# Second attention in eight pairs: reordering its first and last stages on three engines

## The edit

VectorE now rotates pair 1 as well as pair 0; its softplus of pair 2 stands behind the score operations of pair 0. TensorE gets 14 identity products after the first attention's last output projection, 8 and 4 (from 6 and 5) in the next two steps, and 14, 14 and 18 before the output products of the last three steps. The sums of the third norm over tiles 0 to 11 are taken one step earlier, and the rows are normed in runs of four, between the last pair's own operations. TensorE transposes run 0 ahead of the last output product and runs 1 and 2 behind it; ScalarE copies run 2 after the second part of the norm.

```diff
--- before.py
+++ after.py
@@ -367,7 +367,7 @@
                 g.tensor_tensor(TT[:, n % 2, :, 1, 0:16], MC[:, :, 0, :], MS[:, :, 1, :], ALU.subtract).then_inc(b["rot"], 1)
                 g.tensor_tensor(TT[:, n % 2, :, 1, 16:32], MS[:, :, 0, :], MC[:, :, 1, :], ALU.add).then_inc(b["rot"], 1)
             for n in range(PAIRS):
-                if n >= 1:
+                if n >= 2:
                     rotated(n)
                 blocks(n)
             def gather(t):
@@ -529,9 +529,10 @@
                 if n == PAIRS - 1:
                     root_inverse(a, AT_3, 3, 0, LATE)
                 if n == PAIRS:
-                    for m in range(3):
+                    for m in range(2):
                         copied(m)
             root_inverse(a, AT_3B, 4, LATE, T)
+            copied(2)
             copied(3)
             a.wait_ge(in_moe, 16 * 3)
             a.wait_ge(c["totals"], 1)
@@ -686,16 +687,18 @@
                     v.wait_ge(b["ms"], n)
                 v.scalar_tensor_tensor(out=SPL[:, :, :, :].rearrange("p g a d -> p g (a d)"), in0=LG[:, :, :], scalar=LINEAR,
                                        in1=qkv[:, :, 1, :], op0=ALU.min, op1=ALU.max).then_inc(b["sp"], 1)
-            def rotate_first():
-                v.wait_ge(b["sp"], 1)
+            def rotate_first(n):
+                v.wait_ge(b["sp"], n + 1)
                 halves = SPL[:, :, :, :].rearrange("p g a d -> p (g a) d")
                 full = [128, 36, 16]
+                if n >= 1:
+                    v.wait_ge(b["rot"], 2 * n)
                 v.tensor_tensor(MC[:, :, :, :].rearrange("p g a d -> p (g a) d"), halves, bc(cosT[:, :].unsqueeze(1), full), ALU.mult).then_inc(b["mc"], 1)
                 v.tensor_tensor(MS[:, :, :, :].rearrange("p g a d -> p (g a) d"), halves, bc(sinT[:, :].unsqueeze(1), full), ALU.mult).then_inc(b["ms"], 1)
-                v.wait_ge(b["mc"], 1)
-                v.wait_ge(b["ms"], 1)
-                v.tensor_tensor(TT[:, 0, :, 1, 0:16], MC[:, :, 0, :], MS[:, :, 1, :], ALU.subtract).then_inc(b["rot"], 1)
-                v.tensor_tensor(TT[:, 0, :, 1, 16:32], MS[:, :, 0, :], MC[:, :, 1, :], ALU.add).then_inc(b["rot"], 1)
+                v.wait_ge(b["mc"], n + 1)
+                v.wait_ge(b["ms"], n + 1)
+                v.tensor_tensor(TT[:, n, :, 1, 0:16], MC[:, :, 0, :], MS[:, :, 1, :], ALU.subtract).then_inc(b["rot"], 1)
+                v.tensor_tensor(TT[:, n, :, 1, 16:32], MS[:, :, 0, :], MC[:, :, 1, :], ALU.add).then_inc(b["rot"], 1)
             def normalise(n):
                 v.wait_ge(b["pv"], n + 1)
                 v.reciprocal(inv[:, :, :, :], weighted[:, :, :, 128:132]).then_inc(b["inv"], 1)
@@ -736,32 +739,38 @@
             def normalise_x2(first, last):
                 for t in range(first, last):
                     v.tensor_scalar(xe[:, t, :], X[:, t, :], mean[:, t:t + 1], rstd[:, t:t + 1], ALU.subtract, ALU.mult).then_inc(c["xe"], 1)
-            for n in range(-2, PAIRS + 1):
+            for n in range(-2, PAIRS):
                 if 0 <= n - 1:
                     normalise(n - 1)
-                if n + 2 < PAIRS:
+                if n + 2 < PAIRS and n != 0:
                     softplus(n + 2)
-                if n == -2:
-                    rotate_first()
-                if n == PAIRS - 1:
-                    v.wait_ge(x2_stats, LATE)
-                    norm_sums(v, AT_3, 0, LATE)
+                if n < 0:
+                    rotate_first(n + 2)
                 if n == 1:
                     shifts(2, EARLY, T)
-                if 0 <= n < PAIRS:
+                if 0 <= n:
                     turn_scores(n)
                     centred_scores(n)
+                if n == 0:
+                    softplus(2)
                 if 0 <= n - 1:
                     turn_sums(n - 1)
-                if 0 <= n < PAIRS:
+                if 0 <= n:
                     turn_probs(n)
                 if 0 <= n - 1:
                     residual2(n - 1)
-                if n == PAIRS - 1:
-                    v.wait_ge(rstd_ready, 4)
-                    normalise_x2(0, LATE)
+                if n == PAIRS - 2:
+                    v.wait_ge(x2_stats, LATE)
+                    norm_sums(v, AT_3, 0, LATE)
+            v.wait_ge(rstd_ready, 4)
+            normalise_x2(0, 4)
+            normalise(PAIRS - 1)
+            turn_sums(PAIRS - 1)
+            normalise_x2(4, 8)
+            residual2(PAIRS - 1)
             v.wait_ge(x2_stats, T)
             norm_sums(v, AT_3B, LATE, T)
+            normalise_x2(8, LATE)
             v.wait_ge(rstd_ready, 5)
             normalise_x2(LATE, T)
             n = [0]
@@ -1077,10 +1086,10 @@
             turn_normed(0)
             weigh(B - 1, 3)
             turn_inverses(B - 1, 3)
-            for n in range(-3, PAIRS + 1):
+            for n in range(-3, PAIRS):
                 if n == -1:
                     t.wait_ge(x1_ready, T)
-                if 0 <= n < PAIRS:
+                if 0 <= n:
                     latent_scores(n)
                 if n == PAIRS - 1:
                     keep_busy(6, 0)
@@ -1088,25 +1097,30 @@
                     turn_queries(n + 1, 0)
                     turn_keys(n + 1)
                     turn_queries(n + 1, 1)
-                if 0 <= n + 3 < PAIRS:
+                if n + 3 < PAIRS:
                     queries_and_keys(n + 3)
+                if 0 < n + 4 < PAIRS:
+                    turn_normed(n + 4)
                 if n == -3:
                     project_out(T - 1)
-                if 0 < n + 4 < PAIRS:
-                    turn_normed(n + 4)
+                    keep_busy(14, 4)
                 if n == -2:
-                    keep_busy(6, 4)
+                    keep_busy(8, 4)
                 if n == -1:
-                    keep_busy(5, 5)
-                if 0 <= n - 1 < PAIRS - 1:
+                    keep_busy(4, 5)
+                if n + 3 >= PAIRS:
+                    t.wait_ge(b["on"], n)
+                    t.wait_ge(b["keys"], min(n + 2, PAIRS))
+                    keep_busy(18 if n == PAIRS - 1 else 14, 6)
+                if 0 <= n - 1:
                     latent_out(n - 1)
-                if 0 <= n < PAIRS:
+                if 0 <= n:
                     weigh_compressed(n)
-                if n == PAIRS:
-                    for m in range(3):
-                        turn_rows_of(m)
-                    keep_busy(3, 0)
-                    latent_out(n - 1)
+            turn_rows_of(0)
+            keep_busy(3, 0)
+            latent_out(PAIRS - 1)
+            turn_rows_of(1)
+            turn_rows_of(2)
             def route(n):
                 t.wait_ge(c["xeT"], n + 1)
                 for m in range(4 * n, 4 * n + 4):
```

## What the kernel has to compute

```python
x = x + xattn(ctx, ctx, layernorm(x))
x = x + attn(layernorm(x))            # the second attention
x = x + ffn(layernorm(x))             # the third norm, then router and experts

def attn(x):
    c_kv = x @ W_dkv
    c_q = x @ W_dq
    query_c = (c_q @ W_uq); query_r = pope(c_q @ W_qr, angles)
    key_c = c_kv @ W_uk;    key_r = pope(x @ W_kr, angles)
    scores = (query_c . key_c + query_r . key_r) * scale
    out = softmax(scores) @ (c_kv @ W_uv)
    return out @ W_out

def pope(x, angles):                  # softplus, then a rotation of two halves
    mu1, mu2 = split(softplus(x), 2)
    return concat([mu1 * cos - mu2 * sin, mu1 * sin + mu2 * cos])

def ffn(x):
    logits = x @ w_router.T; topw, topi = top_k(softmax(logits), 2)
    ...
```

## The kernel as it stood

| what | before |
| --- | --- |
| median of 3 executions | 449.22 us (443.7 to 449.9) |
| the profiled execution, its time | 448.15 us |
| the profiled execution, its span | 446.3 us |
| TensorE products, busy | 396.1 us (89%) |
| TensorE weight loads, busy | 315.7 us (71%) |
| VectorE, busy | 316.9 us (71%) |
| ScalarE, busy | 313.1 us (70%) |
| GpSimd, busy | 236.9 us (53%) |
| mean granted TensorE clock | 0.959 |

### One profiled run, no edit

One profiled execution on the slowest core, in us unless ns is written; L12 is line 12 of the kernel. 1 busy time (PEld: TensorE's weight loads), 2 busy tenths in 40 slices (PEclk: granted clock), 3 DMA queues, 4 the chain that ended last, 5 costly groups with the idle time before them and its releaser, 6 DMA issues. The chain is left out here.

```text
span 446.3 us, 13896 instructions
## 1 busy us (share of the span) xinstructions
PE 396.1 (89%) x4062; PEld 315.7 (71%) x4062; DVE 316.9 (71%) x935; ACT 313.1 (70%) x892; POOL 236.9 (53%) x449
## 2 busy tenths in 40 slices
PE   2989999999999999999995888986987999999930
PEld 2466777777777777777764666665777999999930
DVE  5567887888878878788784358978767455555636
ACT  4468888898888889888886487743114777777524
POOL 0735656556566566565632277781002777776530
PEclk9999999999999999999999699989959999999995
DMA  6224333331233111111000000000100221111026
GB/s 177 66 81 146 102 88 90 98 88 51 84 88 101 35 36 47 35 47 36 24 3 0 1 1 0 3 1 1 70 26 12 55 56 54 54 49 49 32 73 239
DMA packets 21201, 25.67 MB, mean 58 GB/s; under 512 B 4464, under 2 KB 17712, under 8 KB 21040
## 3 DMA queue, kind: packets, MB, share of 16 engines
q1 hardware_dynamic: 18688, 21.04, 16.1%
q0 software_dynamic: 2048, 4.20, 3.1%
q10 hardware_dynamic: 432, 0.02, 0.1%
HBM read 21.05 MB, written 4.19 MB: 57 GB/s over the span
## 5 line engine op out<-in xcount | busy, mean ns | idle before, releaser
L430 ACT ACTIVATE PR<-PS,nmax 128x257 f32<-128x257 f32 x256 | 118.2, 475 | 25.4 <-DVE nmax L618 25.3
L618 DVE TENSOR_REDUCE nmax<-PS 128x1 f32<-128x257 f32 x256 | 91.0, 418 | 36.6 <-PE PS L940 36.6
L947 PE MATMUL PS<-I,PR 128*128 128x128 f32 x512 | 66.4, 273 | 0.0
L1151 PE MATMUL PS<-XGT,GU 128*128 (+1 forms) x468 | 58.8, 275 | 0.0
L947 PEld LDWEIGHTS PS<-I,PR 128*128 128x128 f32 x512 | 58.0, 141 | 0.3 <-issue 0.3
L378 POOL DMA_INDIRECT XG<-x_table,IDX x32 | 30.8, 963 | 47.8 <-DVE IDX L839 38.3
L306 POOL TENSOR_TENSOR O<-OM 128x64 f32<-128x64 f32 x64 | 20.5, 321 | 66.9 <-DVE OM L638 66.9
L1151 PEld LDWEIGHTS PS<-XGT,GU 128*128 128x128 f32 x468 | 55.4, 192 | 0.2 <-issue 0.2
L430 ACT ACTIVATION_READ_ACCUMULATOR PR<-PS,nmax 128x1 f32 x256 | 52.0, 203 | 0.0
L940 PE MATMUL PS<-KV,QM 32*128 32x257 f32 x512 | 45.8, 427 | 1.9 <-ACT PR L430 1.2
L301 POOL TENSOR_TENSOR CR<-CR,CL 128x256 f32<-128x256 f32 x64 | 39.3, 616 | 10.2 <-DMA CR<-ctxT 10.2
(11 more groups left out here) (192 smaller groups left out, 759.3 us busy)
## 6 DMA issues: line engine op xcount, KB each, us to landing
CR<-ctxT SPq DMA_DIRECT2D x64, 128.0 KB, 2.1
WE<-w_experts SPq DMA_DIRECT2D x8, 576.0 KB, 3.8
Y<-y_table SPq DMA_DIRECT2D x4, 512.0 KB, 5.1
NAMES<-lanes SPq DMA_DIRECT2D x1, 1288.0 KB, 6.2
X<-x SPq DMA_DIRECT2D x4, 256.0 KB, 4.5
x_table<-xe SPq DMA_DIRECT2D x4, 256.0 KB, 2.4
out<-X SPq DMA_DIRECT2D x4, 256.0 KB, 2.3
XG<-x_table,IDX POOLq DMA_INDIRECT x32, 2.6
```

The costliest lines, as they stand in the source:

```text
L430: a.activation(PR[:, j % 2, gr, 0:S], src, ACT.Exp, bias=bias, accum_out=rsum[:, j % 2, gr:gr + 1]).then_inc(exped, 1)
L618: v.tensor_reduce(nmax[:, gr:gr + 1], bank[gr][:, 0:S], AX.X, ALU.max, negate=True).then_inc(max_ready, 1)
L947: ins = t.transpose(bank[4 + ch][:, 128 * gr:128 * gr + 128], PR[:, j % 2, gr, KC * ch:KC * ch + KC], I128[:, :])
L1151: ins = t.matmul(bank[bk][:, 128 * n:128 * n + 128], GU[:, s % WRING, half + 128 * n:half + 128 * n + 128], XGT[:, bass.ds(tile_of(s, own) ...
```

## On the chip

Change in run time: +0.94%.

The changed kernel took 451.91 us (median of 7 executions, 450.87 to 453.41) against 448.24 us for the kernel before (7 executions, 443.7 to 449.9). The ratio is 1.0094, with a 95% interval of 1.005 to 1.0138: it is slower by about 4 us, clear of the noise, though less than 2%. The profiled execution took 451.93 us with a span of 450.1 us, 3.8 us more than the span before.

What follows compares the result with a forecast made beforehand. TensorE's instruction order was taken to set the pace, with VectorE's turns between its products and half clock lengthening the work. Terms -2.2 + 0.6 + 0.7 + 0.8 - 0.9 gave about -1.0 us: 448.2 us, range 444.3 to 450.8.

Steps and rivals of the forecast that it cites:

- The start: Before pair 1's projection: new identity products fill a 3.23 us wait, so it keeps full clock, saving about 2.2 us.
- the 0.6 us: At the start: pair 2's softplus, now behind three score operations of about 0.7 us each, gives 0.6 us back.
- The last three steps: Before the output products: identity products overfill the waits, clock given back pays at first and third; net cost about 0.7 us.
- the middle wait's cost: Middle of the last three output products: its wait already kept full clock, so overfilling it costs about 1.9 us.
- The 0.7 us: Net cost forecast for the identity products ahead of the last three output products, all three waits together.
- a better clock behind them may give back 0.9 us: Behind the 24 router passes at the end: a better TensorE clock may save 0.9 us.
- the router's new place: After the last output product: 24 formerly hidden router passes, 2.74 us, make the choice of experts start about 0.8 us later.
- its way to a slower kernel: Wait for tiles 8 to 11 drops the clock, router passes double, the start's gain is eaten by its own filler: 451.5 us.

Runs made afterwards that it cites:

- run 2: Not a follow-up run: tiles 8 to 11 of the third norm, one of the groups of four tiles in which its rows are normed.

## Looking back

### Why the prediction was wrong

The forecast was 448.2 us, about 1 us faster than the 449.22 us then known for the kernel before, with a range to 450.8 us. Measured were 451.91 us, and 451.29 us in a second series, 0.9% slower than before both times. Times below are from one profiled execution of each kernel, counted from the last output projection of the first attention, unless they are given as the kernel's time.

**Main cause.** Two things outweigh a real early gain. First, the third norm's rows of tiles 8 to 11 (run 2) are transposed only behind the last output product. TensorE waits 1.76 us for them, its clock falls to half, and the 24 router passes, hidden and 2.74 us long before, take 5.09 us while VectorE waits 4.39 us. All three profiles in which this wait was left empty (1.75 to 1.76 us) show it (5.09, 5.09 and 5.13 us). From pair 6's residual to the choice of experts the new order costs 2.85 us; with the old order put back that stretch was 2.86 us shorter, and with 8 identity products in that wait and nothing else changed it was 2.33 us shorter. Second, the identity products ahead of the output products of the last three steps run on after the sums for these products are ready. They cost 2.10 us against the kernel before, and with them removed pair 6's residual came 3.64 us earlier. With the wait filled and these products removed the kernel took 446.01 us against 451.29 us on the same chip, and was 0.4% faster than before (ratio 0.996, 0.9926 to 0.9994). That the two together turn the loss round is shown by time; the share of each is shown by traces only.

**The start: right, and larger.** The prediction gave 2.2 us for the projection of pair 1 at full clock and took 0.6 us back for the softplus of pair 2, which now stands behind the score operations of pair 0. The projection took 2.29 us instead of 4.39 us. It also started 0.55 us earlier, since pair 1's rows are now turned ahead of the output projection, which the prediction did not count. The projection of pair 2 led by 3.19 us, and that of pair 3, which waits for the later softplus, by 2.30 us, so the 0.6 us were 0.89 us. The scores of pair 5 led by 2.52 us, where 1.6 us was forecast. The kernel before with only the new start had the same 2.52 us. No run separates what the rotation of pair 1 on VectorE gives.

**The last three steps: right mechanism, mis-sized sum.** The prediction set the middle wait's cost at 1.9 us and the sum of the three at 0.7 us, since the clock given back at the first and third was to pay. The middle one cost 1.95 us. The first gave 0.33 us. The third cost 0.48 us: with the 6 products that were there already TensorE does 48 passes in 5.75 us, the output product starts 1.50 us later than before, and its full clock gives only 1.02 us back ahead of the residual. The sum is 2.10 us against the kernel before. The 0.7 us did not follow from the prediction's own figures either. Passes of 3.1 and 4 us in waits of 1.90 and 2.48 us overfill them by about 1.2 and 1.5 us, and with 1.8 us given back at each and 1.9 us lost in the middle that makes 1.0 us.

**The failing step: "a better clock behind them may give back 0.9 us".** The sum put the router's new place at 0.8 us and expected the clock to improve behind it. The place cost 0.52 us. The clock did not improve but fell behind the wait of 1.76 us that the new place makes, which cost 2.33 us: against the 0.9 us to be given back a miss of 3.2 us, the largest of all terms. It also came back about 3.4 us later in the choice of experts, where 24 identity passes took 4.61 us instead of 4.18 us, and another 0.44 us were lost by the time the list of rows was ready. The sign of this term was wrong. The prediction had named this fall as its way to a slower kernel, at 451.5 us, but supposed that the start's gain would be eaten by its own filler as well. It was not, and the overfilled waits took its place, so that this number lies near the measured one partly by luck.

The Trainium skill, "TensorE: Matmul & The Clock Gate", section "What's actually happening", says that the gate of TensorE's clock goes by recent activity in a window that runs freely, not in step with the kernel, and that it was seen at two levels only. By that rule, a wait can be harmless in one execution and costly in the next. The traces agree: the clock is 1.00 or 0.50 in the stretches shown that a change of level does not cross. The same projection, behind the same waits of 0.84 and 0.73 us and the same instructions, took 2.29 us in the changed kernel and 3.98 us in the kernel with both losses taken out.

**What was not in the sum.** In the profiled execution 0.95 us more are lost in the experts, where one slot ran at half clock. The second profile of the same kernel lost 2.46 us there, the kernel before with only the new start 2.40 us, and the kernel before none. In nine profiles the first slots kept the full clock in four, the kernel before and the three with TensorE's wait for run 2 filled, and lost it in the other five. The wait ahead, for the first gathered rows, was 1.64 to 1.78 us in the four and 1.80 to 2.59 us in the five, too close to build on. Whether the change makes this fall more frequent was not settled, so part of what filling the wait gives may come from here.

### What to carry to other kernels

Filler in a wait is paid in full whenever it outlasts the wait, and the clock that it saves was perhaps not going to be lost: size it by the measured wait. At the start 28 passes that ended with the wait gave 2.1 us; 3.36 us of filler in a wait of 1.24 us cost 1.95 us. A wait behind which the clock held in one profile is no safe one either: behind this 1.24 us it held in three of four profiles without filler and fell inside the product in the fourth. When work is moved to free an engine early, follow what else hangs behind it. Here VectorE's last residual came 2.47 us earlier than before, and the router's products, cheap only because they were hidden, came on the path at half speed. Count from an event ahead of the change and tabulate the lead at each later one; here that showed in which stretch each microsecond was lost.

### What the runs showed of the hardware

The level of TensorE's clock does not follow from the length of the last wait. Ahead of three output products in the last steps, waits of about 1.9, 1.24 and 2.5 us were followed by half, full and half clock in the kernel before, by full, full and half with the identity products removed from the changed kernel, and by full, half (from inside the product) and full in the kernel before with only the new start. In one execution it fell behind waits of 0.84 and 0.73 us and made a projection 3.98 us long, which took 2.29 us behind the same waits in another. Nor did it come back at once when TensorE was busy: in the changed kernel it was 0.50 in every microsecond from 321 to 326 us, with TensorE busy all of that time, nearly all of it on the router's passes. Executions of one kernel spread by 2 to 7 us (448.06 to 450.2 us with the old norm order put back, 443.5 to 450.3 us for the kernel before), and the clock goes with it: in the last series the executions of the kernel before with a mean clock of 0.962 took 443.5 to 445.8 us, those with 0.949 or less 448.2 to 450.3 us. So a lead of 2.5 us that the trace showed up to the scores of pair 5 was still not clear of the noise after a dozen executions (ratio 0.9972, 0.9931 to 1.0012).

VectorE's subtraction of the score maxima and GpSimd's rotation product, which overlap, slow each other in turn: in the changed kernel the subtraction of pair 1, which started together with a product of 1.41 us, took 1.96 us, and those of the next four pairs, which started 0.05 us ahead of the product, took 0.69 us beside a product of 1.90 us. The Trainium skill, "GPSIMD Engine Reference", section "1. Specifications", says that GpSimd shares its interfaces to the memory SBUF with VectorE, and that VectorE's instructions with two inputs from SBUF contend with it. The trace agrees with it: the subtraction has two such inputs, and one of the two partners is slowed, by 1.27 or by 0.49 us. No run here varied this.
